# Graph attention with a residual layer norm: four operations placed elsewhere, and the last head written out behind TensorE's loop

### What is the reference?

```python
h = (x @ W.T + b).reshape(N, H, DH).transpose(1, 0, 2)          # N = 6144, H = 8, DH = 64
a = jnp.einsum('hnd,hdk->hnk', h, aw)
scores = leaky_relu(a[:, :, 0][:, :, None] + a[:, :, 1][:, None, :], 0.2)
p = where(mask, softmax(where(mask, scores, NEG), axis=2), 0.0)  # mask = adj > 0
out = jnp.einsum('hij,hjd->hid', p, h)
x = layernorm(x + out.transpose(1, 0, 2).reshape(N, H * DH))
```

### What was edited?

Two of the wide takes move ahead of the first word, and the other four follow after words 1, 2, 4 and 5. The first chunk's load of the residual is issued in the second head, behind two raw tiles. GpSimd norms five of a chunk's eight row tiles instead of three, and ScalarE three instead of five. At the end, the shift of the bank before is computed between the reciprocal and the additions of the next bank. TensorE's last frame is written out behind the loop, and its last twelve tiles go bank by bank instead of its last three.

```diff
--- before.py
+++ after.py
@@ -25,6 +25,7 @@
 POOL_FRAME, DVE_FRAME = len(POOL_TILES), len(DVE_TILES)
 RING = 12
 EDGE = 3
+LAST_EDGE = 12
 FRONT_MASKS = TILES - 6
 MASKS_FIRST = (0, 7, 7, 7, 7, 7, 7, 6)
 MASKS_LATER = (0, 4, 8, 8, 8, 8, 8, 4)
@@ -43,7 +44,7 @@
 XS = 4
 STEPS = TILES + LATE
 PRODUCTS = FULL + KB + 1
-LATE_TAKES = (1, 3, 5, 6, 8, 9)
+LATE_TAKES = (1, 2, 4, 5)
 BOUND_AT = 36
 HALF_STEP = 100.0
 RAW = 2
@@ -303,7 +304,7 @@
         return h[:, i // STORE_T % 2, :, i % STORE_T, :]
 
     frames = CHUNKS * HEADS
-    POOL_NORM = 3
+    POOL_NORM = 5
     LAST = (HEADS - 1) * DH
 
     def tiles_in(b):
@@ -428,6 +429,9 @@
 
                     for k in range(RAW, 2 * RAW):
                         load_raw(c, h, k)
+                    if h == 1:
+                        sp.wait_ge(g_rest_set, 1)
+                        load_res(c)
                     load_pieces(f, h, 2)
                     for k in range(2 * RAW, masks):
                         load_raw(c, h, k)
@@ -455,13 +459,14 @@
                 sp.wait_ge(pool_normed, (c + 1) * POOL_NORM)
                 sp.dma_start(out_chunks[bass.ds(c, 1)].rearrange("o i t f -> (o i) t f"), res[:, :, :]).then_inc(stored, 16)
 
+            def load_res(c):
+                sp.dma_start(res[:, :, :], x_chunks[bass.ds(c, 1)].rearrange("o i t f -> (o i) t f")).then_inc(res_loaded, 16)
+
             def first_head_done(c, follows):
                 if follows:
                     store(c - 1)
                     sp.wait_ge(stored, c * 16)
-                else:
-                    sp.wait_ge(g_rest_set, 1)
-                sp.dma_start(res[:, :, :], x_chunks[bass.ds(c, 1)].rearrange("o i t f -> (o i) t f")).then_inc(res_loaded, 16)
+                    load_res(c)
 
             def load_x(m):
 
@@ -789,6 +794,8 @@
                 dve.wait_ge(halves_set, a * 4 + 3)
                 nc.vector.tensor_tensor(expo[:, a, :], arg[:, a, :], lead[:, a, :], ALU.subtract).then_inc(halves_set, 1)
                 dve.wait_ge(halves_set, a * 4 + 4)
+                if a == 1:
+                    take_wide(FULL + 6)
                 low = out.bitcast(f16).rearrange("p (n two) -> p n two", two=2)[:, :, 0]
                 nc.vector.tensor_scalar(low, expo[:, a, :], LEAST_REST, None, ALU.max).then_inc(words_set, 1)
 
@@ -835,12 +842,13 @@
                 make_packed(1, r_word[:, :], 3)
                 dve.wait_ge(words_set, 2)
                 nc.vector.tensor_scalar(neg_r_word[:, :], r_word[:, :], -1.0, None, ALU.mult).then_inc(words_set, 1)
+                take_wide(FULL + 7)
                 dve.wait_ge(words_set, 3)
 
             def end_of_front(made):
 
-                for i in range(FULL + 6, TILES):
-                    if LATE_TAKES[i - FULL - 6] == made:
+                for i in range(FULL + 8, TILES):
+                    if LATE_TAKES[i - FULL - 8] == made:
                         take_wide(i)
                         if i == TILES - 1:
                             dve.wait_ge(h_maxed, TILES + LATE)
@@ -913,7 +921,7 @@
                     if norm and k == MOMENTS_AT + CT + 10:
                         invert_std(c - 1)
 
-            def add_bank(b):
+            def add_bank(b, between):
 
                 own = slice(tiles_in(b)[0], tiles_in(b)[-1] + 1)
                 n = len(tiles_in(b))
@@ -925,6 +933,7 @@
                                         ).then_inc(bank_dens, 1)
                 dve.wait_ge(bank_dens, b + 1)
                 nc.vector.reciprocal(inv[:, own], den[:, own]).then_inc(bank_invs, 1)
+                between()
                 dve.wait_ge(bank_invs, b + 1)
                 for k in tiles_in(b):
                     cols = res[:, k, LAST:F_OUT]
@@ -953,9 +962,7 @@
                 for k in range(CT):
                     nc.vector.bn_stats(late_moments[:, k, 0, :], res[:, k, 0:LAST]).then_inc(early_moments, 1)
                 for b in range(BANKS):
-                    add_bank(b)
-                    if b:
-                        shift_bank(b - 1)
+                    add_bank(b, (lambda: shift_bank(b - 1)) if b else (lambda: None))
                 shift_bank(BANKS - 1)
                 dve.wait_ge(bank_shifts, BANKS)
                 for k in tiles_in(BANKS - 1):
@@ -1242,15 +1249,19 @@
                     if g == SPANS - 1 and b < BANKS - 1:
                         last.then_inc(banks_done, 1)
 
-            with pe.Fori(0, frames) as f:
-                h_odd = f & 1
+            def head(f, h_odd, edge):
+
                 pe.wait_ge(vals_loaded, (f + 1) * 16)
                 by_bank(f, h_odd, 0, range(EDGE))
                 by_tile(f, h_odd, 0, range(EDGE, SPAN))
                 with pe.Fori(1, SPANS - 1) as g:
                     by_tile(f, h_odd, g, range(SPAN))
-                by_tile(f, h_odd, SPANS - 1, range(SPAN - EDGE))
-                by_bank(f, h_odd, SPANS - 1, range(SPAN - EDGE, SPAN))
+                by_tile(f, h_odd, SPANS - 1, range(SPAN - edge))
+                by_bank(f, h_odd, SPANS - 1, range(SPAN - edge, SPAN))
+
+            with pe.Fori(0, frames - 1) as f:
+                head(f, f & 1, EDGE)
+            head(frames - 1, 1, LAST_EDGE)
 
 
 def build(nc, t):
```

### What did one profiled run look like?

One profiled execution on the slowest core, in us unless ns is written; L12 is line 12 of the kernel. 1 busy time (PEld: TensorE's weight loads), 2 busy tenths in 40 slices (PEclk: granted clock), 3 DMA queues, 4 the chain that ended last, 5 costly groups with the idle time before them and its releaser, 6 DMA issues.

```text
span 2293.7 us, 87049 instructions
## 1 busy us (share of the span) xinstructions
PE 2266.8 (99%) x37357; PEld 2179.6 (95%) x37357; DVE 2201.8 (96%) x2110; ACT 1864.1 (81%) x1839; POOL 1631.5 (71%) x1001
## 2 busy tenths in 40 slices
PE   9999999999999999999999999999999999999997
PEld 4559999999999999999999999999999999999997
DVE  7789999999999999999999999999999999999998
ACT  3348898987899887899897899897899987877775
POOL 7668899977767667767667666766676766666664
PEclk9999999999999999999999999999999999999999
DMA  8986654551544441544341454441444441311110
GB/s 294 311 282 199 197 170 151 187 169 37 202 147 129 157 138 37 179 152 147 125 162 45 155 164 144 134 156 55 147 156 147 138 142 61 110 49 62 37 37 37
DMA packets 94592, 318.22 MB, mean 139 GB/s; under 512 B 9792, under 2 KB 21184, under 8 KB 88384
## 3 DMA queue, kind: packets, MB, share of 16 engines
q1 hardware_dynamic: 88480, 295.60, 39.3%
q10 hardware_dynamic: 6048, 22.02, 2.8%
HBM read 281.02 MB, written 36.57 MB: 138 GB/s over the span
## 4 chain that ended last, share of the span: by engine, by line
PE 87%; DVE 7%; issue 2%; ACT 2%; DMA 1%; POOL 1%; DVEq 0%; SPq 0%; ACTq 0%; POOLq 0%
PE acc L1218 40%; PE acc L1220 40%; DVE word L864 5%; PE s_ps L1141 5%; DVE moments L874 1%; DMA x_t<-x_t_dram 1%; PE s_ps L1183 1%; ACT word L570 1%; ACT res L604 0%; DMA raw<-adj_t_dram 0%; PE acc L1153 0%; ACT word L572 0%; POOL word L984 0%; DVE spread L879 0%; DVE h L751 0%
## 5 line engine op out<-in xcount | busy, mean ns | idle before, releaser
L1218 PE MATMUL acc<-vals,word 128*128 x18432 | 2094.4, 220 | 5.9 <-POOL word L984 3.1
L1220 PE MATMUL acc<-vals,word 128*128 x18432 | 2094.3, 220 | 0.0
L1218 PEld LDWEIGHTS acc<-vals,word 128*128 128x128 bf16 x18432 | 1800.1, 98 | 7.6 <-issue 7.4
L1220 PEld LDWEIGHTS acc<-vals,word 128*128 128x128 f16 x18432 | 1804.9, 98 | 0.2 <-issue 0.2
L864 DVE SCALAR_TENSOR_TENSOR word<-s_ps,r_word,mask_bytes_even 128x1024 f32<-128x1024 f32 x848 | 1019.8, 1273 | 19.4 <-PE acc L1220 18.0
L864 DVE SCALAR_TENSOR_TENSOR word<-s_ps,r_word,mask_bytes_odd 128x1024 f32<-128x1024 f32 x840 | 1011.5, 1273 | 21.1 <-PE acc L1220 19.0
L570 ACT ACTIVATE word<-s_sb,neg_r_word 128x1024 f32<-128x1024 f32 x576 | 659.8, 1145 | 194.0 <-PE acc L1220 192.7
L984 POOL TENSOR_TENSOR word<-word,mask_bytes_odd 128x1024 f32<-128x1024 f32 x288 | 581.4, 2020 | 295.2 <-ACT word L572 290.0
L984 POOL TENSOR_TENSOR word<-word,mask_bytes_even 128x1024 f32<-128x1024 f32 x288 | 581.3, 2021 | 226.4 <-ACT word L572 221.1
L572 ACT ACTIVATE word<-word,r_word 128x1024 f32<-128x1024 f32 x576 | 663.1, 1151 | 18.7
L561 ACT ACTIVATE mask_bytes_odd<-raw,step 128x1024 uint8<-128x1024 int32 (+1 forms) x144 | 163.4, 1135 | 6.9 <-DMA raw<-adj_t_dram 6.9
(11 more groups left out here) (102 smaller groups left out, 635.0 us busy)
## 6 DMA issues: line engine op xcount, KB each, us to landing
raw<-adj_t_dram SPq DMA_DIRECT2D x246, 512.0 KB, 3.8
vals<-values_dram SPq DMA_DIRECT2D x40, 1560.0 KB, 6.5
s_sb<-s_rows_dram SPq DMA_DIRECT2D x47, 512.0 KB, 3.7
raw<-adj_t_dram ACTq DMA_DIRECT2D x42, 512.0 KB, 5.6
x_t<-x_t_dram SPq DMA_DIRECT2D x60, 256.0 KB, 5.3
values_dram<-vals SPq DMA_DIRECT2D x8, 1560.0 KB, 6.1
res<-x_dram SPq DMA_DIRECT2D x6, 2048.0 KB, 9.6
h_piece<-h_dram SPq DMA_DIRECT2D x28, 384.0 KB, 4.5
```

Of the source, the lines that this page charges most:

```text
L1218: nc.tensor.matmul(out, hi[:, i * P:(i + 1) * P], v, start=first and place == 0, stop=False, skip_group_check=True)
L1220: last = nc.tensor.matmul(out, lo[:, i * P:(i + 1) * P], v, start=False, stop=True, skip_group_check=True)
```

### How long did it take before?

| | before |
|---|---|
| median of 3 runs | 2294.92 us (2294.38 to 2296.88) |
| profiled execution, time | 2295.49 us |
| profiled execution, span | 2293.7 us |
| granted TensorE clock | 0.998 |
| PE busy | 2266.8 us (99%) |
| DVE busy | 2201.8 us (96%) |
| ACT busy | 1864.1 us (81%) |
| POOL busy | 1631.5 us (71%) |

### What happened to the run time?

Change in run time: -0.18%.

| | before | after |
|---|---|---|
| median of 21 runs each, side by side | 2296.80 us | 2292.12 us |
| ratio, with its 95% interval | | 0.9982 (0.9976 to 0.9989) |
| profiled execution, time | 2295.49 us | 2291.26 us |
| profiled execution, span | 2293.7 us | 2289.5 us |

By the ratio the change is worth 0.18% of 2296.80 us, 4.1 us (2.5 to 5.5 us by the interval); the two medians differ by 4.7 us. The two profiled spans differ by 4.2 us, and this difference can be placed.

The account below looks back on a forecast made before the run. TensorE, busy 2266.8 of its 2293.7 us span, was taken to set the end behind the projection. Gains of 2 + 2.5 + 1 + 0.7 = 6.2 us, less 0.7 us for new code, gave 2289.4 us, range 2286.0 to 2293.2 us.

Parts of the forecast that it names:

- With two more tiles of the layer norm on GpSimd, ScalarE takes the sums sooner: 1 us: TensorE's waits for ScalarE's sums: 1 us of 1.6 us would go with two more norm tiles on GpSimd.
- VectorE's takes of the wide products, moved earlier: Ahead of the first head: about 3.4 us of TensorE's waits removed, part returning as waits for words; 2 us counted.
- The first residual's load, moved behind two raw tiles: Second head: ScalarE's mask stood 4.10 us for a raw tile, TensorE waited 3.1 us for GpSimd's words; 2.5 us gained.
- The tail behind the third bank's copy, with twelve tiles by bank: Kernel's end: third bank starts about 1 us sooner, a wait for GpSimd's last word takes 0.3 us back; 0.7 us gained.
- TensorE's last head, written out behind the loop: Last head: 0.7 us taken off the summed gain for the written-out head's new code.
- faster by over 0.2%: Whole kernel's time: chance 0.58, against 0.38 for within 0.2% and 0.04 for slower by over 0.2%.
- The strongest way to a slower end: Last twelve tiles by bank: TensorE waits some 3 us for words, head start lost in first chunk; about 2296 us.

### Why was the prediction right in the time and wrong in some of its terms?

**The main cause.** The kernel became 4.1 us faster (0.18%) because TensorE stood less near its start, by 3.7 us up to the end of the first head and 2.4 us in the second, and the tail gave 1.2 us net. Some 3 us of it were lost again where GpSimd got two more tiles of the layer norm. With the takes alone put back where they were the kernel took 2296.26 us, with the first residual's load alone put back 2295.27 us, and each is 0.9999 of the kernel before. With GpSimd's share of the norm alone put back to three tiles, and the rest as changed, the kernel took 2288.43 us, 0.9970 of the kernel before instead of 0.9982.

**The step that failed: "With two more tiles of the layer norm on GpSimd, ScalarE takes the sums sooner: 1 us".** TensorE's wait for these sums, which ScalarE copies out of PSUM at the end of a head, did go, but the term came out at -3.05 us. The prediction followed the wait that went and not the store of the chunk's output, which hangs on the last normed tile. A chunk has eight heads, and its output is normed and stored in the first head of the next chunk, the ninth at the first chunk border. These are GpSimd's norms there, and behind them its first word (a tile of masked weights) of the next head, in the kernel before and in the changed one:

```profile
571.65 2.29 POOL L1086 TENSOR_SCALAR res<-res,rstd,shift 128x512 f32<-128x512 f32 x3
573.99 2.02 POOL L984 TENSOR_TENSOR word<-word,mask_bytes_odd 128x1024 f32<-128x1024 f32 x1
```

```profile
565.59 3.80 POOL L1093 TENSOR_SCALAR res<-res,rstd,shift 128x512 f32<-128x512 f32 x5
569.35 4.00 POOL L991 TENSOR_TENSOR word<-word,mask_bytes_odd 128x1024 f32<-128x1024 f32 x2
```

They end 4.55 us earlier, but TensorE ran 6.07 us ahead of the kernel before when this head began: against TensorE they end 1.5 us later. GpSimd's first word of the next head is late by that, and TensorE's wait for it takes the place of its wait for the sums. The larger part of the loss follows behind. The chain of waits of the changed kernel from 560 to 612 us (start, length, what) shows it: the norms, then the output's store, then the row of scores for the next head, then ScalarE's work, a word of GpSimd, and TensorE. SyncE's program waits for that store before it loads the next residual and, behind it, the row.

```profile
565.60 0.78 POOL res L1093 x2
566.38 0.72 issue
567.10 1.50 POOL res L1093 x2
568.61 0.79 POOL res L1093
569.41 7.36 DMA out_dram<-res
576.79 0.38 SPq L463
577.43 10.36 DMA s_sb<-s_rows_dram
587.87 1.03 ACT s_ps L560
...
604.49 1.16 ACT word L586
605.69 0.13 issue
605.82 2.03 POOL word L998
607.85 0.13 issue
607.98 0.23 PE acc L1225
```

ScalarE stood 4.50 us for that row. In the kernel before it was 3.59 us, and with three tiles on GpSimd and the rest as changed 3.09 us:

```profile
592.89 1.03 ACT L555 ACTIVATE s_ps<-s_sb 128x1024 f32<-128x1024 f32 x1 [3.59 <-DMA s_sb<-s_rows_dram]
```

From the starts of TensorE's products (a start less the one before it, less 0.057 us for a product), its stalls at this border are 0.84, 0.16, 0.18 and 0.44 us, where the kernel before had one of 0.70 us. Over all five borders the first stall costs 0.13 us more each, 0.7 us; the later ones, behind the row of scores, add up to 2.3 us. That makes 3.0 of the 3.05 us. With the norms moved behind GpSimd's first word of the next head, TensorE no longer waited for that word, but the store came later still: ScalarE stood 8.29 us for the row, TensorE 2.9 us behind it, and the kernel took 2308.77 us. So the store's time counts for more than the word's. No run loaded the row ahead of the store or of the residual, so the shares of the store and of the residual's load in ScalarE's stand are not parted. The row's 512 KB, issued 0.64 us behind the residual's 2 MB, landed after 10.4 us, 1.3 us behind the residual, where the median of that load over the run is 3.7 us. It took 10.8 us in the kernel before, so what the change moved is the start of this load and not its length. The Trainium skill, in "DMA: Bandwidth & Descriptors" under "Queues, rings and completion order", says that each DMA engine takes a ring's descriptors in their order, though a later one may finish its write before an earlier one. The two landings, in the order of their issue, fit this.

**VectorE's takes of the wide products, moved earlier: 2 us counted, 3.7 us measured.** That TensorE would no longer wait for them was read rightly, 3.4 us of waits by the records and 4.1 us from the last transposes of the front to the first product of the attention. What was wrong is that part of it should return as waits for words. VectorE is 96% busy, but part of what was left was waiting for TensorE: in the changed kernel it makes words from 178.60 us on without a wait where it had waited 2.7 us for TensorE between 180 and 300 us before. TensorE had no wait for VectorE's words, not even with GpSimd's three tiles put back, where it ran 5.6 us ahead of the kernel before at every border. GpSimd, too, kept up through the first head of the changed kernel; in the execution with its three tiles put back, which leaves that head's code as it is, TensorE waited 0.47 us for one of its words there.

**The first residual's load, moved behind two raw tiles: 2.5 us counted, 2.41 us measured.** The step held: ScalarE's stand for a raw tile in the second head fell from 4.10 to 1.87 us, and TensorE's stalls in the second head from 3.8 to 1.5 us. With the load put back, ScalarE stood 3.46 us for the raw tile again and the second head took 0.96 us longer than before the change; a stretch at half the clock, which cost 1.6 us, is part of this.

**The tail behind the third bank's copy, with twelve tiles by bank: 0.7 us counted, 1.17 us measured** (1.67 us, less 0.50 us that TensorE lost in the last twelve tiles, for which 0.3 us were counted). The mechanism was as predicted: VectorE stood 2.03 us inside the second bank for a standard deviation that ScalarE takes behind all three copies. The gain was mis-sized: the third bank's sums began 2.08 us behind the start of the bank's copy, 3.58 us before, so 1.5 us sooner where 1 us was counted. With that deviation taken ahead of the second copy the tail became 9.43 instead of 11.41 us, in one execution.

**TensorE's last head, written out behind the loop: 0.7 us taken off for its code, nothing measured.** With it kept and only three tiles by bank, the first bank of the 47th head and that of the 48th were both copied 2.57 us earlier than in the kernel before.

The terms that came out too small by 2.8 us together (takes, tail, code) made up for most of the 4.05 us by which the norm term was too large; the sum was 5.5 us and 4.2 us came. That the time came so near is in part luck, as these errors pointed against each other. The outcome given the largest chance, faster by over 0.2% at 0.58, is not the one that the measured 0.18% falls in, which was given 0.38; the interval, 0.11 to 0.24%, reaches into both. The strongest way to a slower end, 3 us of waits for words in the last twelve tiles, came to 0.50 us, behind a word of GpSimd: VectorE was ahead, and had waited 0.25 us for TensorE before its last word.

### What carries over to other kernels?

Before work moves from a busy engine to an idler one, follow what waits for its last piece: GpSimd was 71% busy and ScalarE 81%, and yet two tiles moved to GpSimd put the last tile 1.5 us later against TensorE, and a store, two loads and the next head's words hung on it. A high busy share is no proof that an engine can't follow: look at what it waits for, since time that VectorE had waited for TensorE was there to be used. When one bank is made ready early, the engine behind it must also take it early; here ScalarE's order of three copies first and the deviation behind them held back 2 us.

### What did the runs show of the hardware?

TensorE's granted clock fell to 0.50, its lower level of 1.2 GHz, for 3.2 us behind a stall of 2.88 us (norms behind GpSimd's first word, 598.0 to 601.2 us), and again for 3.2 us behind one of 2.41 us (residual load put back, 257.2 to 260.4 us); products then started 0.11 us apart instead of 0.057 us, so each case lost 1.6 us beside the stall. With the norms behind GpSimd's first word it came behind three of the five borders, after stalls of 2.88, 2.94 and 3.38 us, and not behind the other two, where the longest stalls were 2.80 and 2.45 us. In the kernel before, a stall of 2.41 us in the second head had no such stretch behind it; the windows around it show a granted clock of 1.00:

```profile
259.00:262.00 3.00, 0.76 (x14) 1.00 0.00 0
262.00:265.00 3.00, 3.00 (x57) 1.00 0.23 20
```

What tells the two stalls of 2.41 us apart, the runs do not show.
